# Reordering the fill and emptying one tile slot in seven steps of a vision-tower kernel

**Profile.** One profiled execution on the slowest core, in us unless ns is written; L12 is line 12 of the kernel. 1 busy time (PEld: TensorE's weight loads), 2 busy tenths in 40 slices (PEclk: granted clock), 3 DMA queues, 4 the chain that ended last, 5 costly groups with the idle time before them and its releaser, 6 DMA issues.

```text
span 656.0 us, 16762 instructions
## 1 busy us (share of the span) xinstructions
PE 617.0 (94%) x6232; PEld 574.3 (88%) x6232; DVE 476.1 (73%) x1389; ACT 356.4 (54%) x881; POOL 341.4 (52%) x363
## 2 busy tenths in 40 slices
PE   2958899999999999999999999999999999999983
PEld 2957889999999999999998999999998889999872
DVE  1543777788787879788787878878785969685732
ACT  0004245656565665655566565656566768586551
POOL 0015657456564546647454645656455767685410
PEclk9979999999999999999999999999999999999997
DMA  9981818081735537634638264453020212010011
GB/s 243 267 169 31 185 24 189 14 182 56 156 94 113 131 71 161 130 88 92 131 66 178 51 132 104 87 125 65 6 62 15 54 22 61 15 40 17 23 37 38
DMA packets 39250, 61.10 MB, mean 93 GB/s; under 512 B 4545, under 2 KB 36098, under 8 KB 36226
## 3 DMA queue, kind: packets, MB, share of 16 engines
q1 hardware_dynamic: 34608, 53.39, 37.5%
q10 hardware_dynamic: 4562, 6.64, 4.2%
HBM read 40.75 MB, written 9.63 MB: 77 GB/s over the span
## 4 chain that ended last, share of the span: by engine, by line
PE 76%; POOL 7%; DVE 6%; issue 4%; DMA 2%; ACT 2%; ACTq 1%; DVEq 0%; POOLq 0%
PE bank L1008 70%; PE bank L1139 3%; POOL mix_t_lo L470 2%; POOL sumdif L448 1%; DMA x_raw<-in_x 1%; POOL sumdif L449 1%; DMA h<-h_rows 1%; DVE h_rows L873 1%; DVE st L735 1%; POOL sm L440 1%; ACTq L382 1%; POOL u_spec L464 1%; DVE x_t L714 1%; PE bank L1060 1%; PE bank L1179 0%
## 5 line engine op out<-in xcount | busy, mean ns | idle before, releaser
L1008 PE MATMUL bank<-w_tok,x_t 128*128 128x192 f32 x1368 | 251.2, 335 | 20.1 <-DVE x_t L714 12.4
L1008 PEld LDWEIGHTS bank<-w_tok,x_t 128*128 128x128 f32 x1368 | 226.0, 194 | 28.2 <-DMA b_tok<-in_tok_b 12.4
L470 POOL TENSOR_TENSOR mix_t_lo<-mix,mix_t_hi 96x392 fp32r<-96x392 f32 x64 | 65.2, 1019 | 82.1 <-ACT mix_t_hi L581 82.0
L714 DVE STREAM_TRANSPOSE x_t<-x_raw 128x768 f32<-128x768 f32 x95 | 91.7, 967 | 16.6 <-DMA x_raw<-in_x 16.6
L464 POOL TENSOR_TENSOR u_spec<-v_own,v_cross 98x384 f32<-98x384 f32 x64 | 64.3, 1005 | 52.3 <-DVE v_cross L783 52.0
L475 POOL TENSOR_TENSOR sm<-sm,halves 98x16 f32<-98x16 f32 x16 | 46.6, 2912 | 68.4 <-DVE sm L820 68.4
L533 ACT ACTIVATE xln<-h,sm 98x192 f32<-98x192 f32 x128 | 62.6, 540 | 25.4 <-DVE sm L761 25.4
L590 ACT ACTIVATE xn<-h_rows,sm 98x192 f32<-98x192 f32 x128 | 61.3, 542 | 25.1 <-DVE sm L830 25.1
L1008 PE MATMUL bank<-w_p_hi,mix_t_hi 96*98 96x192 f32 (+1 forms) x256 | 70.1, 274 | 1.1 <-POOL mix_t_lo L470 0.7
L1008 PE MATMUL bank<-w_v_hi,spec_hi 96*98 96x192 f32 x256 | 67.7, 264 | 2.2 <-DVE v_cross L783 1.7
L726 DVE TENSOR_TENSOR h_rows<-bank,b_tok 128x192 f32<-128x192 f32 x98 | 33.6, 343 | 46.9 <-PE bank L1008 46.9
(11 more groups left out here) (118 smaller groups left out, 1287.4 us busy)
## 6 DMA issues: line engine op xcount, KB each, us to landing
x_raw<-in_x SPq DMA_DIRECT2D x88, 336.0 KB, 8.0
out<-h_rows SPq DMA_DIRECT2D x64, 147.0 KB
h<-h_rows SPq DMA_DIRECT2D x224, 36.8 KB
x_raw<-in_x SPq DMA_DIRECT2D x12, 192.0 KB, 9.2
x_raw<-in_x ACTq DMA_DIRECT2D x12, 192.0 KB, 11.2
pack<-in_pack ACTq DMA_DIRECT2D x1, 1198.0 KB
x_raw<-in_x SPq DMA_DIRECT2D x8, 144.0 KB, 8.6
x_raw<-in_x ACTq DMA_DIRECT2D x8, 144.0 KB, 10.1
```

The source lines that it names most:

```text
L470: nc.gpsimd.tensor_tensor(lo[0:CH, :, :], mix[i % 2][:, :, :], hi[0:CH, :, :].bitcast(F32), ALU.subtract).then_inc(s_mix_lo, 1)
L714: nc.vector.transpose(x_t[n % XT][:, :, :, :].rearrange("p c u t -> p u c t"), src[:, :, :, at].rearrange("p u r (s x) -> p s u r x", s=2) ...
L1008: return nc.tensor.matmul(dst, lhsT, rhs, start=start, stop=stop, **kw)
```

**Old kernel.**

- time, median of 3 runs: 657.29 us (656.55 to 658.7)
- time of the profiled execution: 657.77 us
- its span: 656.0 us
- TensorE busy (PE): 617.0 us, 94%
- VectorE busy (DVE): 476.1 us, 73%
- ScalarE busy (ACT): 356.4 us, 54%
- GpSimd busy (POOL): 341.4 us, 52%
- TensorE in the chain that ended last: 76%
- bytes moved by DMA: 61.10 MB, mean 93 GB/s

**Computes.**

```python
h = _L0_tok_ref(x, W_tok, b_tok)          # (64,196,768) @ (768,192) + b
h = h + attn(layernorm(h)); h = h + ffn(layernorm(h))

def attn(x):
    z_star = softmax(einsum('bnc,ch->bhn', x, W_A), axis=-1)
    roll = z_star[:, :, (pos[None, :] - pos[:, None]) % N] / N   # a circulant matrix
    V = einsum('bnc,cd->bnd', x, W_V) ...
    return einsum('bhij,bhjd->bhid', roll, V) ... @ W_proj + b_proj

def ffn(X):
    logits = einsum('bmd,dnp->bmnp', l2(X), l2(slot_params) * scale)
    D, C = softmax over experts, softmax over all 32 slots
    X_tilde = einsum('bmd,bmnp->bnpd', l2(X), D)
    H = gelu(X_tilde @ W_down + b_down);  Y_tilde = H @ W_up + b_up
    return einsum('bnpd,bmnp->bmd', Y_tilde, C)
```

**Change tried.**

`LEAD` grows from 3 to 4, so that 18 tiles are embedded in the fill. The slot 4 holds no tile in steps 5 to 11, and the tiles run out in step 12. `keep_warm` goes from 13 calls in the steps to 7. In the fill, the packed tables are loaded in two parts: `ident`, `fwd` and `w_a` first with a semaphore of their own, the others with the weights behind the row moves of quad 0; so are the lead columns of the third group, which SyncE's queue now loads alone. The row moves of quad 0 signal one semaphore for each image, and VectorE waits for each image by itself. The order of tiles, statistics and transforms in `first_step` changes on VectorE and TensorE.

```diff
-LEAD = 3
+LEAD = 4
 FILL = 2 * HT + LEAD
-SKIP = set()
+SKIP = {(5, 4), (6, 4), (7, 4), (8, 4), (9, 4), (10, 4), (11, 4)}
...
-PACKED = (("ident", 128, 128), ("fwd", HALF, 2 * HALF), ("inv", HALF, 2 * TOK), ("headb", HALF, 6 * HALF),
-          ("mask", 128, 2 * SLOTS), ("one", 128, 1), ("w_a", CH, 64), ("slots", CH, 2 * SLOTS), ("scale", CH, 1),
+PACKED = (("ident", 128, 128), ("fwd", HALF, 2 * HALF), ("w_a", CH, 64), ("inv", HALF, 2 * TOK),
+          ("headb", HALF, 6 * HALF), ("mask", 128, 2 * SLOTS), ("one", 128, 1), ("slots", CH, 2 * SLOTS), ("scale", CH, 1),
...
+EARLY_TABLES = 128 + 2 * HALF + 64
...
-            done = s_h[quad % 3] if g == LAST[quad] else s_he[g % ROWBUFS]
             for i, c, at, r0, count in PIECES[quad][g]:
+                done = s_he[g % ROWBUFS] if g < LAST[quad] else s_h[quad % 3] if quad else s_h_first[i]
...
-            LOADS = {0: 4, 1: 5, 2: 6, 3: 7, 4: 8, 5: 9, 6: 10, 7: 11, 8: 12, 9: 13}
+            LOADS = {0: 4, 1: 5, 2: 6, 3: 7, 4: 8, 5: 9, 6: 10, 7: 11, 8: 12, 10: 13}
...
             fetch_first(sp, 3, (0,))
-            fetch_first(sp, 4, (0,))
             sp.wait_ge(s_rows, HT)
             move_h(sp, 0, 0, (0,))
-            load_x(sp, 2, (0,))
+            fetch_first(sp, 4, (0, 1))
+            load_x(sp, 2, range(SETS))
             move(1, 0)
...
-            fetch_first(act, 1, (1,))
-            fetch_first(act, 2, (1,))
-            act.dma_start(block_sb[:, :], pack).then_inc(s_const, 16)
-            act.dma_start(w_v, w_v_in).then_inc(s_const, 16)
-            act.dma_start(w_p[0:CH], w_p_in[0:CH]).then_inc(s_const, 16)
-            act.dma_start(w_p[CH:], w_p_in[CH:]).then_inc(s_const, 16)
-            fetch_first(act, 3, (1,))
-            fetch_first(act, 4, (1,))
+            for chunk in range(1, 4):
+                fetch_first(act, chunk, (1,))
+            act.dma_start(block_sb[:, 0:EARLY_TABLES], pack[:, 0:EARLY_TABLES]).then_inc(s_tables, 16)
...
             move_h(act, 0, 0, (1,))
-            load_x(act, 2, (1,))
+            act.dma_start(w_v, w_v_in).then_inc(s_const, 16)
+            act.dma_start(w_p[0:CH], w_p_in[0:CH]).then_inc(s_const, 16)
+            act.dma_start(w_p[CH:], w_p_in[CH:]).then_inc(s_const, 16)
+            act.dma_start(block_sb[:, EARLY_TABLES:], pack[:, EARLY_TABLES:]).then_inc(s_const, 16)
+            step(-1)
             act.wait_ge(s_const, N_CONST)
-            for s in range(-1, QUADS + 1):
+            for s in range(QUADS + 1):
...
             def norm_stats(k, i):
-                if i == 0:
+                if k == 0:
+                    dve.wait_ge(s_h_first[i], 64)
+                elif i == 0:
...
                 turn(n + 4)
                 norm_stats(0, 0)
-                norm_stats(0, 1)
                 rows(n + 2)
                 turn(n + 5)
+                norm_stats(0, 1)
+                rows(n + 3)
+                turn(n + 6)
                 norm_stats(0, 2)
                 norm_stats(0, 3)
                 norm_moments(0)
-                rows(n + 3)
-                turn(n + 6)
-                norm_shift(0)
                 rows(n + 4)
                 turn(n + 7)
-                dve.wait_ge(s_const, N_CONST)
-                split_high()
+                norm_shift(0)
                 rows(n + 5)
                 turn(n + 8)
                 rows(n + 6)
                 turn(n + 9)
                 rows(n + 7)
+                dve.wait_ge(s_const, N_CONST)
+                split_high()
+                turn(n + 10)
                 rows(n + 8)
+                rows(n + 9)
                 head_max(0)
                 turn(FILL)
                 head_norm(0)
                 square_slots()
-                rows(n + 9)
+                rows(n + 10)
                 scale_slots()
...
-            WARM = {11: (5,), 12: (0, 5, 6), 13: (0, 5, 6), 14: (0, 5, 6), 15: (0, 5, 6)}
+            WARM = {12: (5,), 13: (0, 5), 14: (0, 5), 15: (0, 5)}
...
-                for t in range(6):
+                for t in range(8):
                     embed(n + t)
-                pe.wait_ge(s_const, N_CONST)
+                pe.wait_ge(s_tables, 16)
                 forward(0, 0)
-                embed(n + 6)
+                embed(n + 8)
                 forward(0, 1)
                 forward(0, 2)
-                embed(n + 7)
                 forward(0, 3)
-                embed(n + 8)
+                embed(n + 9)
                 heads(0)
                 turn_heads(0)
+                pe.wait_ge(s_const, N_CONST)
                 head_tokens(0)
-                embed(n + 9)
+                embed(n + 10)
```

More of the change, by code:

```diff
@@ L166, in moved @@
 def moved(quad):
-    return 32 * sum(len(PIECES[q][LAST[q]]) for q in range(quad + 1) if q % 3 == quad % 3)
+    return 32 * sum(len(PIECES[q][LAST[q]]) for q in range(1, quad + 1) if q % 3 == quad % 3)
 def moved_early(g):
@@ L282, in build @@
         s_h = [sem(f"s_hq{i}") for i in range(3)]
+        s_h_first = [sem(f"s_h_first{i}") for i in range(QI)]
+        s_tables = sem("s_tables")
         s_he = [sem(f"s_he{i}") for i in range(ROWBUFS)]
@@ L722, in rows @@
                         if LAST[quad] == g - ROWBUFS:
-                            dve.wait_ge(s_h[quad % 3], moved(quad))
+                            after(dve, s_h[quad % 3], moved(quad))
                     after(dve, s_he[g % ROWBUFS], moved_early(g - ROWBUFS))
@@ L1230, in tile @@
                         embed(n)
-                    elif 11 <= s < QUADS and t in WARM[s]:
+                    elif 12 <= s < QUADS and t in WARM[s]:
                         keep_warm()
```

**Estimate beforehand.** It took the fill as bound by transfers, then a chain through four engines, and steps 5 to 12 by TensorE with seven tiles a step. 657.3 - 7.3 (steps) - 4.5 (fill) = 645.5 us, range 641 to 651.5.

**Effect.** The kernel needs nearly the same time, 0.33% less.

| | before | after |
|---|---|---|
| time, median of 20 runs each | 658.37 us (655.16 to 660.84) | 655.46 us (654.26 to 658.74) |
| ratio to before | | 0.9967, 95% interval 0.9951 to 0.9983 |
| span of the profiled execution | 656.0 us | 653.9 us |
| TensorE busy | 617.0 us | 608.6 us |

The change makes the kernel faster, by about 2 us (0.33%), where 11.8 us were forecast.

The account below looks back on a forecast made before the run.

Parts of the forecast that it names:

- the emptied slots and the late end of the tiles: Steps 5 to 12: 11.3 us saved in steps 5 to 10, 4 us given back later, net -7.3 us.
- The fill: Start of the kernel, up to step 0's values: 2.5 us and 2 us saved, sum -4.5 us.
- only 2.5 us at the first forward product: In the fill: first forward product 2.5 us earlier than 51.50, as lead columns share queues with 1.6 MB of tables.
- The path that I had priced as the one to a slower kernel: Fill: lead columns or late tables land some 12 us after they are wanted; about 662 us, chance of slower 0.03.
- One tile fewer between the first forward product and the heads: In the fill: one tile fewer stands between that product and the heads, saving 2 us more.
- Quad 0's rows land near 39 us: In the fill: quad 0's rows, which landed at 42.5 us before, should land near 39 us.
- A slot is worth 1.88 us: Steps 5 to 10: each step loses a slot worth 1.88 us (37.49 against 35.61), 11.3 us saved in six.
- Three tiles more cost 4 us in the stretch of steps 11 and 12: Stretch across steps 11 and 12: with five tiles some 34 us instead of 30.11, giving 4 us back.
- Fewer warm-ups later move nothing: Later steps: dropping warm-ups changes no time, as stretches took 30.11 us with two and 30.09 with three.

**Why the prediction was wrong.**

The prediction was 645.5 us, 11.8 us less than before; measured were 655.46 us, 2 to 3 us less. It held that the emptied slots and the late end of the tiles give 7.3 us, and the fill 4.5 us.

- **The fill: -4.5 us forecast, +2.95 us measured. This is the step that failed.** I wrote that the lead columns share the queues with the tables and would delay the norm's shift a little, "so I expect only 2.5 us at the first forward product". It came 4.3 us later. The main cause of the small gain, shown by a run, is that the change issues the lead columns too late: behind the wait for the first group's patch rows, which ends at 29.4 us, and behind quad 0's row moves, whose issue alone takes from there to 36.1 us. From 26 to 29.4 us DMA moves nothing, and from 29.4 to 36 us 64 GB/s, where it moved 212 before. The lead columns then land at 50.70 us, and VectorE, which works in order, waits 10.11 us for them, with a shift behind it that was ready at 42.13 us. With nothing but these eight loads moved ahead of that wait and the row moves, the kernel took 644.46 us, 0.9775 of the kernel before, and the forward product started at 44.60 instead of 55.83 us. I had counted the bytes that share the rate, at 1.6 MB of tables where 1.3 MB of tables and weights stood behind the row moves, but not set them against it, and I had put the late start at nothing. In 12.6 us (38.1 to 50.7) DMA moved 255 GB/s, 3.2 MB: nearly all of the lead columns' 1.57 MB, 1.33 MB of ScalarE's queue, and the first of the loads behind.
- **The path that I had priced as the one to a slower kernel took place nearly in full.** It wanted the lead columns some 12 us after they are wanted; VectorE waited 10.1 us for them, and by the run with the early loads this cost 68.91 - 57.73 = 11.2 us up to step 0's values. The change stayed a small gain because the steps saved more than the fill lost. That the kernel with the early loads comes near the forecast time is in part luck: its fill is 65.96 - 57.73 = 8.2 us shorter than before, not 4.5, and its steps save less than forecast.
- **One tile fewer between the first forward product and the heads, 2 us: a little too large.** From that product to step 0's values it took 65.96 - 51.50 = 14.46 us before and 68.91 - 55.83 = 13.08 after: 1.4 us.
- **How the two queues share.** From 42 to 44 us, while the big table was under way on ScalarE's queue, that queue moved 65 packets with 0.51 MB and SyncE's queue 66 packets with 0.09 MB of the lead columns. From 46 to 48 us, when ScalarE's queue had drained, SyncE's moved 0.43 MB. So the lead columns had far less than half of the rate beside the table, and all of it afterwards: the 1.33 MB of ScalarE's queue were through at 46 us, when 0.7 MB of the lead columns were still to come. With half of them on ScalarE's queue ahead of its tables the turn could start at 46.40 us, and the kernel took 652.23 us. The Trainium skill, page "DMA: Bandwidth & Descriptors", section "Queues, rings and completion order", says that each DMA engine goes round the queue rows that hold work, packet by packet. The trace agrees: 66 and 65 packets in the same 2 us, and the bytes go by the size of the packets.
- **Order of work, or the load?** Both, the load more. With the loads left late, and the shift and the forward transforms put ahead of the tiles that need them, the forward product started at 45.97 us, but step 0's values only 2.9 us earlier, since four tiles still came behind the load; the kernel took 653.28 us (ratio 0.9933). With the loads early the same point moved by 11.2 us.
- **Quad 0's rows land near 39 us: held.** Its last statistics started at 38.78 us. Nor was it a trouble that VectorE now waits for each image by itself: images 0 to 2 were done before that.
- **A slot is worth 1.88 us: too large.** Six slots were to save 11.3 us; the seven stretches together saved 9.23 us. Between two equal products behind the turned heads, a step takes 37.50 us with the tile and 35.94 without: 1.56. Part of the miss is the cut: the 1.88 us came from one step, step 11 of the kernel before, taken up to the next product but from 0.16 us behind the one at its start. Between equal products it took 35.77 us, a slot of 1.73 us. (Between the turned heads themselves it took 35.61, but then the product behind them starts 0.39 us later, 0.23 with the tile, and that falls to the next step.) The tile itself holds TensorE for about 2.06 us. Without it the last projection starts 0.99 us behind the product ahead of it instead of 0.83, since it waits for GpSimd's difference (495.21 + 1.03 = 496.24 us, the product starts at 496.30), which waits for ScalarE's copies; with the 0.16 us behind the heads that makes 1.74. The last 0.17 us fit VectorE's larger work in each of these steps (29.44 us, and 26.92 in step 11 before); no run took this apart.
- **Three tiles more cost 4 us in the stretch of steps 11 and 12: held**, 33.91 against 30.11 us, 3.8 us.
- **Fewer warm-ups later move nothing: held** for the stretches of steps 12 to 14 (30.10 and 30.09 us). The end took 0.74 us more, with the granted clock down in another place. Four warm-ups put back did not win it back (655.32 us, and 62.8 us for that stretch), and the run with the shift and the transforms put ahead needed 60.74 us for it with as few. So the number of warm-ups is not shown to be the cause.
- **The two halves add up.** The new fill with full slots took 1.0002 of the kernel before: a fill that loses 2 to 3 us (step 0's values start at 68.06 us there, 65.96 before), one tile less in step 11 (the stretch takes 33.64 us, 35.61 before), and an end that is 1.7 us longer (62.87 us, 61.20 before). The whole gain of the change comes from the steps.

**What to carry to other kernels.**

Ahead of moving loads behind something, ask what that thing waits for, and whether it moves bytes or only takes issue time. Here loads were put behind a wait for computed rows and behind seven microseconds of small row moves; DMA moved nothing for 3.4 us and used a third of its time in the next 6.6.

For a transfer with a deadline, add up all bytes that are in flight with it, on both queues, divide them by the measured rate, and compare with the time at which it is wanted. A table in large packets on the other queue takes far more than half of the rate from a load in small ones for as long as it lasts. Look also at what stands behind the transfer in an engine's order.

The price of a slot is taken between two equal instructions and from more than one step, and it is asked what the slot had covered: here 0.3 to 0.5 us of a tile of 2.06 us.

**What the runs showed of the hardware that was not expected.**

- After the idle time from 42.9 us on, the granted clock fell to 0.67 and then 0.50 (of 2.4 GHz, so 1.2 GHz), and stayed at 0.55 from 52 to 56 us, although TensorE was busy again from 52.05 us; the first tile took 3.95 instead of 2.14 us. When the wait vanished (lead columns early), the clock stayed at 1.00 through the whole fill. The Trainium skill, page "TensorE: Matmul & The Clock Gate", section "What's actually happening", says that the idle array is held at 1.2 GHz and that activity releases it to 2.4 GHz; the trace agrees with both levels.
- The same code at the end of the kernel, behind the same point in step 14, took 61.20 us in the kernel before and 62.87 us in the one with only the fill changed, at mean granted clocks of 0.92 and 0.90, and 60.74 us at 0.93 in the one with the shift and the transforms put ahead and fewer warm-ups. The place where the clock falls moves from program to program, so a difference of 1 us there is not to be read as the change's.
